# A graph network of four layers: the attention's projection moved into the rounds that make the edge records, and the reload by chunk spread over three queues

## What was changed

In `build_records` the 50 rounds are unrolled, and each one now also projects one node tile: a transpose of the tile's rows, a copy on ScalarE, one product against the three weights, the bias on VectorE, the store of `v` and `q` to DRAM, and the copy of `k` on ScalarE instead of VectorE. TensorE turns the blocks of round r + 1 before the products of round r. The comparison and the reduction that count the edges become one instruction with an accumulated output. The store of the table goes through SyncE's queue behind the load of a later block of edge features. In `plan_chunks` the projection is gone, so the three queues start the reload together, with 136 transfers on GpSimd's and 140 on each of the others; the heads of the tiles read their positions four at a time. A few lines on signatures are left out.

```diff
@@ -247,7 +247,10 @@
     s_tr, s_trc, s_bias, s_rec = sem("attr_turned"), sem("attr_turned_copied"), sem("bias_made"), sem("record_made")
     s_pad, s_padout, s_cnt = sem("pad_made"), sem("pad_stored"), sem("edges_counted")
     s_ends = sem("tile_ends_made")
+    s_xt, s_xtc, s_xmm, s_out, s_own = (sem("vqk_" + n) for n in ("turned", "turned_copied", "product", "out", "keys_kept"))
+    s_store = [sem(f"vqk_stored{k}") for k in range(2)]
     rounds = EC // ROUND
+    assert rounds == NT
     with ExitStack() as ctx:
         def sb(name, shape, dt=F32):
             return ctx.enter_context(nc.sbuf_tensor(name, shape, dt))
@@ -264,6 +267,8 @@
         attr_t = sb("attr_t", [P, 2, 4, P])
         rec = sb("rec", [EP, 2, ROUND, RECW])
         pad = sb("pad", [P, RECW])
+        every = sb("every", [EP, EC])
+        rows_t, out = sb("vqk_t", [P, 2, D]), sb("vqk_o", [P, 2, 3 * D])
         rec_i = rec[:, :, :, :].bitcast(I32)
         attr_d = A["edge_attr_32"].rearrange("(p i) k -> p (i k)", p=EP)
         rec_d = m.rec_dram[0:E, :].rearrange("(p i) w -> p i w", p=EP)
@@ -281,11 +286,22 @@
                 sp.dma_start(next_i[EP - 1:EP, 0:EC - 1], A["dst"][1 + (EP - 1) * EC:E].rearrange(
                     "(a i) -> a i", a=1)).then_inc(s_e, 16)
 
-                def load(r, k, i):
+                def load(r):
                     after(sp, s_tr, r - 1)
-                    sp.dma_start(attr[:, k, :], attr_d[:, bass.ds(r * (ROUND * EDIM), ROUND * EDIM)]
-                                 ).then_inc(s_attr[k], 16)
-                in_pairs(sp, rounds, load)
+                    sp.dma_start(attr[:, r % 2, :], attr_d[:, r * ROUND * EDIM:(r + 1) * ROUND * EDIM]
+                                 ).then_inc(s_attr[r % 2], 16)
+
+                def store(t):
+                    sp.wait_ge(s_out, t + 1)
+                    sp.dma_start(m.table_vq[t * P:(t + 1) * P, :], out[:, t % 2, 0:2 * D]).then_inc(s_store[t % 2], 16)
+                load(0)
+                load(1)
+                for r in range(rounds):
+                    if r + 2 < rounds:
+                        load(r + 2)
+                    store(r)
+                for k in range(2):
+                    sp.wait_ge(s_store[k], 16 * (NT // 2))
                 sp.wait_ge(s_pad, 2)
                 sp.dma_start(m.rec_dram[E:E + 2 * P, :].rearrange("(k p) w -> p k w", p=P),
                              pad[:, :].unsqueeze(1).broadcast_to([P, 2, RECW])).then_inc(s_padout, 16)
@@ -293,29 +309,56 @@
 
             @block.tensor
             def _(pe):
-                def turn(r, k, i):
-                    pe.wait_ge(s_attr[k], i * 16 + 16)
+                def turn(r):
+                    k = r % 2
+                    pe.wait_ge(s_attr[k], r // 2 * 16 + 16)
+                    after(pe, s_trc, r - 1)
 
                     for q in range(4):
                         last = pe.transpose(m.ps_t[:, k, q * P:q * P + EP], attr[:, k, q * P:(q + 1) * P],
                                             m.ident[0:EP, 0:EP])
                     last.then_inc(s_tr, 1)
+                    after(pe, s_xtc, r - 1)
+                    pe.transpose(m.ps_o[:, k, 1, 0:P], m.X[:, r, :], m.ident[:, :]).then_inc(s_xt, 1)
+
+                def products(r):
+                    k = r % 2
                     pe.wait_ge(s_trc, r + 1)
                     after(pe, s_rec, r - 1)
                     for q in range(4):
                         last = pe.matmul(m.ps_k[0:EP, k, q * EDIM:(q + 1) * EDIM], attr_t[:, k, q, 0:EP],
                                          m.edge_w[:, :], start=True, stop=True)
                     last.then_inc(s_bias, 1)
-                in_pairs(pe, rounds, turn)
+                    pe.wait_ge(s_xtc, r + 1)
+                    after(pe, s_out, r - 1)
+                    pe.matmul(m.ps_o[:, k, 0, 0:3 * D], rows_t[:, k, :], m.w_vqk[:, :], start=True, stop=True
+                              ).then_inc(s_xmm, 1)
+                turn(0)
+                for r in range(rounds):
+                    if r + 1 < rounds:
+                        turn(r + 1)
+                    products(r)
 
             @block.scalar
             def _(act):
-                def copy(r, k, i):
+                def copy(r):
+                    k = r % 2
                     after(act, s_bias, r - 1)
                     act.wait_ge(s_tr, r + 1)
                     act.copy(attr_t[:, k, :, 0:EP], m.ps_t[:, k, :].rearrange("p (q e) -> p q e", q=4)[:, :, 0:EP]
                              ).then_inc(s_trc, 1)
-                in_pairs(act, rounds, copy)
+                    after(act, s_xmm, r - 1)
+                    act.wait_ge(s_xt, r + 1)
+                    act.copy(rows_t[:, k, :], m.ps_o[:, k, 1, 0:P]).then_inc(s_xtc, 1)
+
+                def keep(t):
+                    act.wait_ge(s_out, t + 1)
+                    act.copy(m.own[:, t, :], out[:, t % 2, 2 * D:3 * D]).then_inc(s_own, 1)
+                for r in range(rounds):
+                    copy(r)
+                    if r > 0:
+                        keep(r - 1)
+                keep(rounds - 1)
 
             @block.vector
             def _(dve):
@@ -331,24 +374,35 @@
                 dve.tensor_copy(tile_end[:, :], tile_end_i[:, :])
                 dve.drain()
 
-                def record(r, k, i):
-
-                    dve.drain()
-                    dve.tensor_scalar(below[:, :], dst_f[:, :], tile_end[:, bass.ds(r, 1)], None, ALU.is_lt)
-                    after(dve, s_rec_out[k], i * 16)
-                    dve.wait_ge(s_bias, r + 1)
-                    at = bass.ds(r * ROUND, ROUND)
+                dve.memset(every[:, :], 1.0)
+                dve.drain()
+
+                def project(t):
+                    k = t % 2
+                    after(dve, s_store[k], t // 2 * 16)
+                    after(dve, s_own, t - 1)
+                    dve.wait_ge(s_xmm, t + 1)
+                    dve.tensor_tensor(out[:, k, :], m.ps_o[:, k, 0, 0:3 * D], m.b_vqk[:, :], ALU.add).then_inc(s_out, 1)
+
+                def record(r):
+                    k = r % 2
+                    dve.scalar_tensor_tensor(below[:, :], dst_f[:, :], tile_end[:, r:r + 1], every[:, :], ALU.is_lt, ALU.mult,
+                                             accum_out=edges_below[:, r + 1:r + 2])
+                    after(dve, s_rec_out[k], r // 2 * 16)
+                    at = slice(r * ROUND, (r + 1) * ROUND)
                     dve.tensor_copy(rec_i[:, k, :, R_SRC], src_i[:, at])
                     dve.tensor_copy(rec[:, k, :, R_DST], dst_i[:, at])
                     dve.tensor_copy(rec[:, k, :, R_TYP], typ_i[:, at])
                     dve.tensor_copy(rec[:, k, :, R_NEXT], next_i[:, at])
-                    dve.drain()
-                    dve.tensor_reduce(edges_below[:, bass.ds(r + 1, 1)], below[:, :], AX, ALU.add)
+                    dve.wait_ge(s_bias, r + 1)
                     dve.tensor_tensor(rec[:, k, :, R_BIAS:R_BIAS + H0],
                                       m.ps_k[0:EP, k, 0:4 * EDIM].rearrange("p (e h) -> p e h", h=H0),
                                       m.b_edge[0:EP, :].unsqueeze(1).broadcast_to([EP, ROUND, H0]),
-                                      ALU.add).then_inc(s_rec, 1)
-                in_pairs(dve, rounds, record)
+                                      ALU.add)
+                    dve.drain().then_inc(s_rec, 1)
+                for r in range(rounds):
+                    record(r)
+                    project(r)
                 dve.drain()
                 dve.tensor_tensor(m.tile_edges[:, :], edges_below[:, 1:TILES + 1], edges_below[:, 0:TILES],
                                   ALU.subtract)
@@ -370,15 +424,16 @@

-def plan_chunks(nc, m, A, sem, meanwhile):
+def plan_chunks(nc, m, A, sem):
 
 
     s_pe, s_v, s_r = sem("plan_products"), sem("plan_steps"), [sem("records_in_sp"), sem("records_in_act")]
 
-    PAIRS, by_pool = NCH // 2, NCH // 2 * 3 // 5 // (2 * U) * (2 * U)
-    by_other = (PAIRS - by_pool) // 2
+    PAIRS = NCH // 2
     pieces = EARLY // (2 * LOT_G) - 1
-    assert by_other % U == 0 and by_other // U % pieces == 0
+    by_other = PAIRS // 3 // (U * pieces) * (U * pieces) + U * pieces
+    by_pool = PAIRS - 2 * by_other
+    assert by_pool % U == 0
     s_keys, s_twin = [sem(f"early_keys{k}") for k in range(2)], sem("early_twins")
     s_fix = [sem("heads_in_sp"), sem("heads_in_act")]
     s_ramp, s_col = sem("chunk_ramp_made"), sem("columns_made")
@@ -489,14 +544,16 @@
             eng.wait_ge(m.s_gather[0], pool_base + 16 * by_pool)
             for other in s_r:
                 eng.wait_ge(other, 16 * by_other)
-            for t in tiles:
+            for t in range(tiles.start, tiles.stop, U):
+                n = min(U, tiles.stop - t)
                 _, at = nc.values_load_multi_w_load_instructions(
-                    begin_i[0:1, 1, t:t + 1], engines=[engine], min_val=0, max_val=E,
```

(44 more changed lines are left out.)

## The program it belongs to

```python
def _L0_gnn_ref(x, edge_index, edge_attr, qW, qb, kW, kb, vW, vb, eW, eb, oW, ob, ...):
    N, E = (6250, 100000)
    HID, EDIM, H = (128, 32, 8)
    src, dst = (edge_index[0], edge_index[1])
    q = (x @ qW + qb).reshape(N, H, D)
    k = (x @ kW + kb).reshape(N, H, D)
    v = (x @ vW + vb).reshape(N, H, D)
    edge_bias = edge_attr @ eW + eb
    scores = jnp.sum(q[src] * k[dst], axis=-1) / math.sqrt(D) + edge_bias
    mx = jax.ops.segment_max(scores, dst, num_segments=N)
    ...
    ex = jnp.exp(scores - mx[dst])
    den = jax.ops.segment_sum(ex, dst, num_segments=N)
    ...
    attn = ex / den[dst]
    wv = v[src] * attn[:, :, None]
    out = jax.ops.segment_sum(wv, dst, num_segments=N)
    ...
edge_index = jnp.stack([src, dst])
x = _layernorm(x + _L0_gnn_ref(x, edge_index, edge_attr_32, ...), axis=-1)
x = _layernorm(x + _L1_gnn_ref(x, edge_index), axis=-1)
x = _layernorm(x + _L2_gnn_ref(x, edge_index, ...), axis=-1)
x = _layernorm(x + _L3_gnn_ref(x, edge_index, edge_type_8, ...), axis=-1)
return x
```

## Baseline

| | before |
|---|---|
| median of 3 runs | 9328.39 us |
| lowest and highest | 9323.86 and 9331.53 us |
| the profiled execution | 9323.53 us, span 9322.0 us |
| PE busy | 6856.3 us (74%) |
| DVE busy | 4823.1 us (52%) |
| POOL busy | 4362.6 us (47%) |
| ACT busy | 3116.6 us (33%) |

### Its profile

How to read it: one execution, slowest core, us unless ns; L and a number is a source line. 1 busy time by engine, 2 the same in 40 slices (tenths; PEclk the granted TensorE clock), 3 DMA queues, 4 the chain that set the end, 5 groups by cost and what they waited for, 6 DMA issues and landing times. The chain is left out here.

```text
span 9322.0 us, 154655 instructions
## 1 busy us (share of the span) xinstructions
PE 6856.3 (74%) x40368; PEld 5219.1 (56%) x40368; DVE 4823.1 (52%) x17110; ACT 3116.6 (33%) x8262; POOL 4362.6 (47%) x4441
## 2 busy tenths in 40 slices
PE   5447777699261999999999947777457777577775
PEld 5146777577240565656565635555445555277775
DVE  5557777566455333333332256666655555644444
ACT  1024444588120000000000036666366665033332
POOL 1667777577664000000000037777277775077775
PEclk9656566799675999999999965555555555765565
DMA  3568888333000455555555522222222222311113
GB/s 106 90 170 280 279 281 267 96 87 87 16 1 14 173 183 183 180 180 186 180 181 179 186 44 53 51 52 52 40 50 53 53 52 42 119 48 52 52 52 49
DMA packets 584742, 1048.03 MB, mean 112 GB/s; under 512 B 168420, under 2 KB 413524, under 8 KB 549074
## 3 DMA queue, kind: packets, MB, share of 16 engines
q1 hardware_dynamic: 397602, 742.43, 24.5%
q0 software_dynamic: 155168, 284.37, 12.4%
q10 hardware_dynamic: 31248, 13.00, 0.8%
HBM read 851.64 MB, written 187.79 MB: 112 GB/s over the span
## 5 line engine op out<-in xcount | busy, mean ns | idle before, releaser
L1803 PE MATMUL ps_o<-hop_parts,hop_adj 128*128 128x384 bf16 x12985 | 2161.2, 327 | 238.0 <-DVEq L1838 238.0
L1803 PEld LDWEIGHTS ps_o<-hop_parts,hop_adj 128*128 128x128 bf16 x12985 | 1273.2, 98 | 1086.6 <-DVEq L1838 226.3
L1001 POOL TENSOR_TENSOR ln_l_rstd<-ln_l_var,minus_half 128x50 f32<-128x50 f32 x4 | 33.5, 8366 | 2611.9 <-DVE ln_l_var L986 2611.9
L2003 POOL DMA_INDIRECT g2p_got<-table_g,src_idx x832 | 825.5, 992 | 440.7 <-issue 217.4
L1451 POOL DMA_INDIRECT r_got<-table_r,rel_idx x832 | 817.0, 982 | 440.2 <-issue 225.1
L2003 POOL DMA_INDIRECT g1p_got<-table_g,src_idx x832 | 802.4, 964 | 385.9 <-issue 210.6
L1055 POOL DMA_INDIRECT a_got<-table_vq,src_idx x832 | 811.3, 975 | 336.2 <-issue 238.9
L725 POOL DMA_INDIRECT adj_dram<-t_val,t_idx x782 | 827.0, 1057 | 283.8 <-issue 254.5
L948 ACT COPY g1w_t<-ps_t 128x512 f32<-128x512 f32 x5 | 2.9, 585 | 2617.7 <-PE ps_t L932 2617.7
L1842 DVE TENSOR_REDUCE hop_total<-ps_o 128x128 f32<-128x384 f32 x265 | 147.6, 557 | 1212.9 <-PE ps_o L1813 1087.3
L2146 DVE TENSOR_TENSOR gat_sums<-gat_sums,ps_o 128x132 f32 (+1 forms) x1560 | 453.7, 291 | 481.5 <-issue 338.1
(11 more groups left out here) (507 smaller groups left out, 13861.1 us busy)
## 6 DMA issues: line engine op xcount, KB each, us to landing
hop_adj<-adj_dram SPq DMA_DIRECT2D x265, 1568.0 KB, 6.8
adj_dram<-zeros SPq DMA_DIRECT2D x53, 1568.0 KB
acc<-key_dram SPq DMA_DIRECT2D x208, 256.0 KB
rows_dram<-a_got SPq DMA_DIRECT2D x208, 256.0 KB, 4.2
v_rows<-rows_dram SPq DMA_DIRECT2D x208, 256.0 KB
table_r<-rel_o SPq DMA_DIRECT2D x50, 512.0 KB, 2.6
a_got<-table_vq,src_idx POOLq DMA_INDIRECT x832
g1p_got<-table_g,src_idx POOLq DMA_INDIRECT x832
```

Of the source, the lines that this page charges most:

```text
L1803: last = pe.matmul(bank(at), adj[slot][:, s * P:(s + 1) * P], rows(hop, s), start=(s == 0), stop=(s == TILES - 1 and extra))
L2003: pool.indirect_dma_start(got[:, j % STEPS, u, :], None, table, bass.IndirectOffsetOnAxis(ap=m.src_idx[:, c:c + 1], axis=0)).then_inc(s_ga ...
```

## Forecast, written ahead of the run

It took the records as bound by TensorE and the reload by GpSimd's queue. Terms +40 - 103 - 4 = -67 us, with a few us lost on the double buffer's reload, gave 9263 us, range 9233 to 9297.

## Timing with the edit

Change in run time: -0.39%.

| | before | after |
|---|---|---|
| median | 9326.69 us (6 runs, 9322.59 to 9331.53) | 9292.61 us (6 runs, 9282.96 to 9297.07) |
| ratio to before | | 0.9961, 95% interval 0.9949 to 0.9974 |
| span of the profiled execution | 9322.0 us | 9291.3 us |
| PE, DVE, POOL busy | 6856.3, 4823.1, 4362.6 us | 6800.8, 4757.3, 4298.5 us |

The kernel is faster: by 34 us between the medians, and by 0.39% by the ratio above. The profile places the gain and the losses in the stages that were touched. First TensorE's windows in the kernel after, in the columns of the earlier trace rows: length, busy time of PE, PEld, DVE, ACT and POOL, PEclk, DMA share and GB/s.

What follows compares the result with a forecast made beforehand.

Steps and rivals of the forecast that it cites:

- the reload of the records by chunk: Reload stage, bound by GpSimd's queue: 124 us with 136 transfers there, 113 us for 140 on SyncE's; 103 us saved.
- The heads of the tiles: Start of the attention layer: 27.2 us for 24 heads, which may lose 4 us by reading positions four at a time.
- the price of the merged rounds: Records: TensorE needs 4.1 us a round, 4.3 with gaps, instead of about 3.5; over 50 rounds this costs 40 us.
- Hiding ScalarE's copy behind the next turn: Records, TensorE: the change hides ScalarE's copy of the turned block behind the next turn; no separate size given.
- the reload of the double buffer: Records: the reload now waits for the store of the round before, losing a few us in all.
- the product was priced at 0.85 us: Projection's product in each round: 1.65 us at granted clock 0.61, so about 0.85 us at the records' clock of 1.00.
- The forecast's other terms: TensorE's round besides the product: turn 1.07, wait for ScalarE's copy and products 1.88, added transpose 0.27 us.
- The rival that the prediction named: Merged rounds: TensorE's clock falls to its lower level, 7 us a round, costing 175 us, about 9395 us; slower overall 0.04.

## Afterwards

### Why the prediction was right on the direction and half as large as it said

The kernel is 34 us faster because the reload of the records by chunk became 98 us shorter, while the rounds that make the records became 68 us longer. The reload was foreseen. Its length is that of the list of issues that ends last, not of the bytes: GpSimd's queue spent 227 us on 248 transfers. With 136 there and 140 on each of the two other queues, all three starting together, the stage took 128.6 us, 98 us less (forecast: 124 and 103). Two runs show it. With the old shares (248 transfers on GpSimd's queue and 84 on each of the others) put back into the kernel after, it took 9388.18 us, 96 us more than the 9292.61 of the kernel after, and the stage 227.6 us. With new shares alone (192 on GpSimd's queue, 112 on each of the others), the kernel before took 9310.12 us instead of 9327.4, and an estimate from its rows (0.915 us a transfer from 290 us on GpSimd's queue, 0.82 from 404 us on the two others) gives 29 us for an even split: the projection that stood ahead of the two other queues until 402 us had to be moved for the rest. The Trainium skill, in "DMA: Bandwidth & Descriptors", section "Issuing engines are not separate DMA queues", says that issuing from several engines saves only the time on the sequencers, usually small beside the transfers. The trace agrees that issue time is what is saved, but with 12 KB to a transfer it is the whole stage here: 0.915 us a transfer on GpSimd's queue, 0.82 on SyncE's.

The heads of the tiles (the reload of each tile's first chunk), read four positions at a time, went from 27.2 to 19.9 us for 24 of them, and from the first head to the first gather 7.1 us were gained, where 4 had been forecast.

The step that missed is the price of the merged rounds, in which each round of records also projects one node tile. It was put at 40 us, a round at 4.3 us instead of 3.5; the records took 68.3 us longer, a round 4.9 us. Hiding ScalarE's copy behind the next turn worked as forecast: TensorE's 34.8 us of waits for it are gone. Two other things had been read wrongly.

First, the reload of the double buffer, which now waits for the projection, was allowed "a few us"; it cost about 30, a round of 4.9 us instead of 4.3. SyncE issues the load of a block of features behind the store of a projected tile, and that waits for VectorE's bias, which waits for TensorE's product. The turn that begins at 85.60 us of the kernel after is followed by the load at 90.98, 5.38 us later, and the turn that needs this load starts at 95.15: two rounds in 9.55 us. TensorE waits 34.5 us for features behind the first rounds, where the kernel before has no such wait.

```profile
PE ps_t L318 <- DMA attr<-in_edge_attr_dram: 34.5, 41, 2.6
```

With the loads issued three rounds ahead, with no other edit and no more buffers, the kernel took 9200.68 us, 92 us less than the kernel after and 127 less than the kernel before. With SyncE waiting as before and only the order of load and store swapped, it took 9284.27 us. These two kernels differ by that wait alone, and by 84 us. So the load's place behind the wait is the cause, and the transfer of the store is at most a small part.

Second, the product was priced at 0.85 us, on the ground that the granted clock of the records was 1.00 and 1.65 us had been measured at 0.61. The product took 1.63 us. These are the windows of the kernel after in the middle of the records and later; the last three columns are PEclk, DMA share and GB/s.

```profile
84.00:104.00 20.00, 17.30 (x62) 12.51 (x60) 8.56 (x32) 4.17 (x12) 2.12 (x4) 1.00 0.34 101
...
244.00:264.00 20.00, 17.55 (x64) 12.97 (x64) 8.56 (x32) 4.63 (x14) 2.12 (x4) 0.50 0.32 98
```

And a product in each of the two windows.

```profile
88.24 1.63 PE L334 MATMUL ps_o<-w_vqk,vqk_t 128*128 128x384 f32 x2
...
255.17 1.63 PE L334 MATMUL ps_o<-w_vqk,vqk_t 128*128 128x384 f32 x2
```

The column says 1.00 (2.4 GHz) in one and 0.50 (1.2 GHz) in the other, and the product takes 1.63 us in both. With the loads ahead the same product takes 0.89 us, also in windows that say 1.00. So the lengths of the instructions tell the level, and TensorE was at its lower one in the window at 84 us, whatever the column says. The column shows 1.00 from 0 us, when TensorE has done almost nothing, as in this window of the kernel before; that it shows a starting value until the first recorded change is the likely reading, and no run here proves it. What is shown is that it can be wrong for a whole stage: with the old shares of the reload put back, which leaves the records as they are, all 50 products took 1.63 us and the column says 1.00 from 54 to 299 us. The turn of the kernel before, 1.07 us, is also that of the lower level (1.10 in the kernel after, 0.65 with the loads ahead).

```profile
0.00:54.00 54.00, 0.42 (x2) 0.42 (x3) 8.42 (x16) 1.29 (x2) 1.30 (x11) 1.00 0.49 138
```

The forecast's other terms were too large by nearly as much: they were summed by lengths, whereas the starts lie closer, 0.88 us for the turn, 0.21 for the tile's transpose and 1.54 for the bias products. The two errors cancelled by luck: TensorE's part is 4.1 us from one turn's start to the next where no wait follows (139.99 to 144.06), and 4.3 to the end of the product where one does, as had been forecast.

The Trainium skill, in "TensorE: Matmul & The Clock Gate", section "What's actually happening", says that the lower level is the default and activity releases it; and in "Seeing it yourself" it warns that the recorded clock events have been seen to be unreliable. The trace agrees with both: the lengths begin at the lower level and become short only after work, and the recorded clock does not fit them. That work alone did not always do it: with the old shares put back no product of 50 became short. In "FP8 and Floating Point Precision", section "TensorE Precision Notes", it says that true float32 takes four passes; 4 x 384 columns are an estimated 1.28 us at 1.2 GHz and 0.64 us at 2.4 GHz. From the product's start to the next turn's the trace with the loads ahead has 1.42 us at 66.41 and 0.73 us at 70.18, which fits the two levels.

The two misses are coupled, and this is where the room lies. In the kernel after TensorE rises to the upper level now and then, reaches the next turn sooner, waits longer for the late features, and falls back. It rose twice, each time in the second of two rounds without a wait between them, and was back at the lower level behind waits of 2.55 and 2.29 us. These are its rows around 144 us.

```profile
142.63 1.63 PE L334 MATMUL ps_o<-w_vqk,vqk_t 128*128 128x384 f32 x2
144.06 1.04 PE L318 MATMUL ps_t<-ident,attr 125*128 125x125 f32 x4
...
146.14 0.89 PE L334 MATMUL ps_o<-w_vqk,vqk_t 128*128 128x384 f32 x2
149.59 1.10 PE L318 MATMUL ps_t<-ident,attr 125*128 125x125 f32 x4 [2.55 <-DMA attr<-in_edge_attr_dram]
```

Neither the unbroken work nor the length of one wait decides alone. Two such rounds from 56.50 us and two from 159.23, 8.3 us of work each, passed without a rise; and with each projection product issued twice TensorE kept the upper level over a wait of 2.18 us at 267.87 and lost it behind one of 1.73 at 159.75. What else it takes is not shown.

With each projection product issued twice and the loads left late, the kernel took 9283.5 us, no more than the 9292.61 of the kernel after: TensorE worked 5.8 us instead of 4.3 between two waits, and 32 of 50 added products were short, against 2 of 50 in the kernel after. Its busy time in the records fell from 210.0 to 178.1 us although it did 50 products more. So with nothing changed in the loads, its rate rose with its work. Of the 96 us by which early loads shorten the records, 7 are waits (34.5 to 27.3 us); nearly all of the rest is the shorter instructions (busy 210.0 to 120.5 us). Whether the same would follow from any other way to lengthen the unbroken work was not tried. The rival that the prediction named, a lower clock that makes a round 7 us, did not come about, since the rounds had been at the lower level before the change already.

The sum of the stages is thus 68.3 - 98.4 - 7.1 = -37 us, and the measured time fell by 34 us, where 64 were forecast. Nearly all of the shortfall is the 28 us by which the records were longer than forecast.

### What to carry to other kernels

When a stage gets a second stream of work, follow the queue that feeds it: an issue that stands behind a store inherits the store's wait, and with two buffers that wait is paid in every round. Issue each load as soon as its buffer is free, ahead of anything that waits for results. Take TensorE's level from the length of a known instruction at both levels, and sum a loop from start to start, not from lengths.

### What the runs showed of the hardware

- The same float32 product of 384 columns took 1.63 us in windows with a recorded clock of 1.00 and of 0.50, and 0.89 us in others with 1.00.
- The share of idle time alone does not tell the level: TensorE waited for features 34.5 us of some 243 in the kernel after, at the lower level nearly throughout, 27.3 us of some 147 with early loads, at the upper level from 70 us on, and 60.3 us of some 237 with the doubled product and late loads, at the upper level in most rounds. With the old shares put back it was at the lower level in all 50 rounds, with 32.9 us of such waits.
- The granted clock can read 1.00 through a whole stage at the lower level: with the old shares put back it did from 54 to 299 us, while each of 50 such products took 1.63 us.
- Work added to TensorE can be free or nearly so: 50 more products changed the time from 9292.61 to 9283.5 us with late loads, and from 9200.68 to 9209.96 us with early ones; neither difference is clear of the spread of the runs.
- A 250 KB load of edge features took 4.2 to 4.6 us from issue until TensorE went on (90.98 to 95.15 and 85.75 to 90.33 in the kernel after, 162.72 to 167.24 with early loads), as long as TensorE's whole round in the kernel after.
